# Nine instead of eleven column blocks multiplied during a nearest-neighbour search

### What does this kernel compute?

```python
# layer 0
A0 = a*A + (1-a)*I;  x1 = layernorm(x + relu((A0 @ x) / A0.sum(1) @ W.T + b))
# layer 1
d  = A.sum(1)**-0.5
z  = leaky_relu((d * (A @ (d * x1))) @ W1 + b1, 0.1)
S  = exp(-sqrt(max(|zi|^2 + |zj|^2 - 2 zi.zj, 0) + 1e-10) / 2), the 4 largest of each row kept
A2 = S + A;  d2 = A2.sum(1)**-0.5
y  = layernorm(x1 + (d2 * (A2 @ (d2 * x1))) @ W2 + b2)
```

### What does the change do?

The search multiplies nine column blocks (groups of 1, 2, 2, 1, 3) instead of eleven, and the late part seven instead of five; 28 steps instead of 20 come after the last scores. The sizes of the pieces in which the late columns' rows come back from DRAM follow. The last tile's rows are stored inside the tail's order of SyncE instead of behind it, and its weights stand one step earlier in GpSimd's order. In the last epilogue, eps is added to the variance by VectorE instead of GpSimd, and rstd is applied 14 steps behind the block's start instead of 6 to 9.

```diff
-    EARLY = [[0], [1, 2], [3, 4], [5, 6, 7], [8, 9, 10]]
-    LATE = list(range(11, NB))
+    EARLY = [[0], [1, 2], [3, 4], [5], [6, 7, 8]]
+    LATE = list(range(9, NB))
-    E0, E1, E2 = 28, 6, 18
+    E0, E1, E2 = 28, 6, 19
-    AT2 = [2, 2, 3, 3, 4, 4, 5, 5, 5, 5, 6, 6, 6, 6, 8, 8, 9, 9]
+    AT2 = [2, 2, 3, 3, 4, 4, 5, 5, 6, 6, 7, 7, 8, 8, 9, 14, 14, 14, 14]
-    FROM, SECOND, G_SECOND, TAIL = 7 * JC, 14 * JC + 5, G1 + 2 * NB, 20
+    FROM, SECOND, G_SECOND, TAIL = 7 * JC, 14 * JC + 5, G1 + 2 * NB, 28
...
-            PARTS = [(44, 48), (48, 52), (52, 60), (60, NT)]
+            PARTS = [(36, 40), (40, 48), (48, 60), (60, NT)]
...
-            save_v3_tile(NT - 1)
-            for s in range(2):
-                sp.wait_ge(v3_out[s], 16 * (NT // 2))
-            load_v3(XP - 1)
+                if n == 10:
+                    save_v3_tile(NT - 1)
+                if n == 16:
+                    for s in range(2):
+                        sp.wait_ge(v3_out[s], 16 * (NT // 2))
+                    load_v3(XP - 1)
...
-            save_ue(len(RUNS) - 1)
             load_res(0)
             for k in range(CHE, len(chunks)):
+                if k == CHE + 4:
+                    save_ue(len(RUNS) - 1)
...
-                    if START2[b] + 10 == 2 * k:
+                    if START2[b] + 16 == 2 * k:
                         save_out(b)
...
-                if n == 9:
+                if n == 8:
                     weigh_a(NT - 1)
                     weigh_b(NT - 1)
...
+            def find_rstd2(b):
+                pool.wait_ge(ep2, E2 * b + 15)
+                nc.gpsimd.tensor_tensor(rstd, var4, minus_half, ALU.pow).then_inc(rstd_done, 1)
...
-                        find_rstd(ep2, E2 * (b - 2) + 14, NB + b - 2)
+                        find_rstd2(b - 2)
...
+                elif n < 14:
+                    norm(ep2, base, n, 6, None, y2)
+                elif n == 14:
+                    dve.wait_ge(ep2, base + 14)
+                    wait(dve, rstd_done, NB + b)
+                    nc.vector.tensor_scalar(var4, aggr[:, :, 1], EPS, None, ALU.add).then_inc(ep2, 1)
                 else:
-                    norm(ep2, base, n, 6, NB + b + 1, y2)
+                    t = n - 15
+                    dve.wait_ge(rstd_done, NB + b + 1)
+                    nc.vector.tensor_scalar(y2[:, t, :], y2[:, t, :], aggr[:, t, 0:1], rstd[:, t:t + 1],
+                                            ALU.subtract, ALU.mult).then_inc(ep2, 1)
...
-                    if first[2, b] + 1 + 2 * t == g:
+                    if first[2, b] + 1 + 3 * t == g:
                         weighted(b * TI + t)
```

More of the change, by code:

```diff
@@ L585, in _ @@
                     if b > 1 and t == 3:
-                        find_rstd(ep2, E2 * (b - 2) + 14, NB + b - 2)
+                        find_rstd2(b - 2)
                     gather(b * TI + t)
-            find_rstd(ep2, E2 * (NB - 2) + 14, 2 * NB - 2)
-            find_rstd(ep2, E2 * (NB - 1) + 14, 2 * NB - 1)
+            find_rstd2(NB - 2)
+            find_rstd2(NB - 1)
         @block.scalar
@@ L762, in split_v2 @@
                 c = LATE[n]
-                act.wait_ge(v3n_in[[0, 1, 2, 2, 3][n]], 16)
+                act.wait_ge(v3n_in[[0, 1, 1, 2, 2, 2, 3][n]], 16)
                 nc.scalar.activation(v_hi[:, c * TI:(c + 1) * TI, :], sc[0][:, c * TI:(c + 1) * TI, :],
@@ L779, in _ @@
                     scale_x1(NT - 1)
-                if n >= 16:
-                    split_v2(n - 16)
+                if n >= 22:
+                    split_v2(n - 22)
             for g in range(GE, G2):
@@ L786, in _ @@
                     save_ue(len(RUNS) - 1)
-                if g == GE + 2:
-                    split_v2(4)
+                if g == GE + 4:
+                    split_v2(6)
         @block.vector
@@ L990, in _ @@
                 if g < GE:
-                    if g - tail[0] >= 16:
-                        split_v2(g - tail[0] - 16)
+                    if g - tail[0] >= 22:
+                        split_v2(g - tail[0] - 22)
                     continue
-                if g == GE + 2:
-                    split_v2(4)
+                if g == GE + 4:
+                    split_v2(6)
                 b = (g - GE) // (2 * len(LATE))
                 for t in range(TI):
-                    if first[2, b] + 1 + 2 * t == g:
+                    if first[2, b] + 1 + 3 * t == g:
                         weighted(b * TI + t)
@@ L1005, in _ @@
                             epilogue2(b, n)
+            for n in range(E2):
+                if START2[NB - 2] + AT2[n] >= G2:
+                    epilogue2(NB - 2, n)
             add_part(NB - 1)
```

### What does the profiler show before the change?

How to read it: one execution, slowest core, us unless ns; L and a number is a source line. 1 busy time by engine, 2 the same in 40 slices (tenths; PEclk the granted TensorE clock), 3 DMA queues, 4 the chain that set the end, 5 groups by cost and what they waited for, 6 DMA issues and landing times.

```text
span 3945.3 us, 49961 instructions
## 1 busy us (share of the span) xinstructions
PE 3693.2 (94%) x18242; PEld 3017.1 (76%) x18242; DVE 2885.9 (73%) x2322; ACT 2614.1 (66%) x3028; POOL 2077.6 (53%) x1503
## 2 busy tenths in 40 slices
PE   6889999999999999999998999999999999967887
PEld 5777778888888888777776788888888888746665
DVE  5777777666666665788887987778777787846776
ACT  5776666666666555577766788888878777743443
POOL 3444444434433333100001578888888888858886
PEclk8999999999999999999999999999999999988988
DMA  9999999999999999888980345555544545566775
GB/s 328 386 378 369 371 364 360 348 343 346 341 328 318 313 306 299 314 325 329 346 328 19 111 151 187 187 185 187 183 174 176 174 175 173 191 242 239 281 266 206
DMA packets 359683, 1050.08 MB, mean 266 GB/s; under 512 B 29232, under 2 KB 81904, under 8 KB 309264
## 3 DMA queue, kind: packets, MB, share of 16 engines
q1 hardware_dynamic: 277520, 761.63, 57.4%
q10 hardware_dynamic: 73728, 268.47, 17.2%
q0 software_dynamic: 8192, 16.79, 1.3%
HBM read 740.75 MB, written 306.02 MB: 265 GB/s over the span
## 4 chain that ended last, share of the span: by engine, by line
PE 66%; POOL 10%; DMA 8%; DVE 7%; issue 4%; ACT 3%; SPq 1%; POOLq 0%; DVEq 0%; ACTq 0%
PE acc L1039 10%; PE t_ps L1025 10%; PE acc L1041 9%; PE acc L1040 9%; POOL sc L577 8%; PE t_ps L1141 5%; PE t_ps L1143 5%; PE t_ps L1142 5%; PE t_ps L1150 4%; DMA a_nat<-in_adj_dram 4%; DMA a_nat<-at_scratch 3%; DVE a_lo L796 3%; PE x_ps L1049 3%; PE x_ps L1047 3%; PE x_ps L1048 3%
## 5 line engine op out<-in xcount | busy, mean ns | idle before, releaser
L603 ACT ACTIVATE a_hi<-a_nat 128x1024 fp32r<-128x1024 f32 x784 | 826.9, 1058 | 484.1 <-PE acc L1041 368.6
L466 POOL TENSOR_TENSOR fold<-a_nat 128x1024 f32<-128x1024 f32 x256 | 617.9, 2414 | 966.9 <-DVE rparts L802 942.8
L796 DVE TENSOR_TENSOR a_lo<-t_ps,a_hi 128x1024 fp32r<-128x1024 f32 x512 | 625.0, 1222 | 540.0 <-ACT a_hi L603 539.7
L528 POOL TENSOR_TENSOR a_lo<-a_nat,a_hi 128x1024 fp32r<-128x1024 f32 x342 | 822.9, 2409 | 195.6 <-ACT a_hi L603 192.3
L1039 PE MATMUL acc<-a_hi,v_hi 128*128 128x512 f32 x1888 | 815.8, 432 | 103.0 <-DVE a_lo L796 97.2
L609 ACT ACTIVATE a_t<-t_ps 128x1024 f32<-128x1024 f32 x512 | 526.3, 1028 | 568.5 <-PE t_ps L1025 416.9
L1041 PE MATMUL acc<-a_lo,v_hi 128*128 128x512 f32 x1888 | 753.2, 399 | 0.0
L1040 PE MATMUL acc<-a_hi,v_lo 128*128 128x512 f32 x1888 | 749.7, 397 | 0.0
L981 DVE MAX8 rparts<-sc 128x8 f32<-128x8192 f32 x64 | 556.4, 8693 | 261.6 <-ACT sc L728 261.6
L728 ACT ACTIVATE sc<-t_ps 128x1024 f32<-128x1024 f32 x512 | 524.3, 1026 | 200.2 <-PE t_ps L1150 143.3
L796 DVE TENSOR_TENSOR a_lo<-a_nat,a_hi 128x1024 fp32r<-128x1024 f32 x442 | 536.5, 1222 | 121.6 <-ACT a_hi L603 116.2
(11 more groups left out here) (109 smaller groups left out, 4710.9 us busy)
## 6 DMA issues: line engine op xcount, KB each, us to landing
a_nat<-at_scratch SPq DMA_DIRECT2D x392, 1024.0 KB, 5.1
a_nat<-in_adj_dram SPq DMA_DIRECT2D x256, 1024.0 KB, 9.7
at_scratch<-a_t ACTq DMA_DIRECT2D x512, 512.0 KB, 6.8
u_scratch<-u_sb SPq DMA_DIRECT2D x95, 256.0 KB, 2.0
y<-u_scratch SPq DMA_DIRECT2D x64, 256.0 KB, 2.7
term<-in_x_dram SPq DMA_DIRECT2D x16, 256.0 KB, 11.4
x_scratch<-y SPq DMA_DIRECT2D x16, 256.0 KB, 9.7
term<-x_scratch SPq DMA_DIRECT2D x64, 64.0 KB, 1.7
```

The source lines that it names most:

```text
L466: nc.gpsimd.tensor_tensor(fold[k % 2][:, :, :], a_nat[slot_of[k]][:, :, 0:IB // 2], a_nat[slot_of[k]][:, :, IB // 2:IB], ALU.add).then_inc ...
L528: nc.gpsimd.tensor_tensor(a_lo[split_of[g]][:, :, :], a_nat[slot_of[g // 2]][:, 2 * (g % 2):2 * (g % 2) + 2, :], a_hi[split_of[g]][:, :, : ...
L603: nc.scalar.activation(a_hi[split_of[g]][:, :, :], src, ACT.Copy).then_inc(hi_done, 1)
L796: nc.vector.tensor_tensor(a_lo[split_of[g]][:, :, :], src, a_hi[split_of[g]][:, :, :], ALU.subtract).then_inc(lo_done, 1)
```

### What were the times without the change?

| | before |
|---|---|
| time, median of 3 | 3960.55 us (3959.9 to 3962.01) |
| the profiled execution's own time | 3947.14 us |
| its span in the profile | 3945.3 us |
| TensorE matmuls busy | 3693.2 us (94%) |
| VectorE busy | 2885.9 us (73%) |
| ScalarE busy | 2614.1 us (66%) |
| GpSimd busy | 2077.6 us (53%) |
| mean granted TensorE clock | 0.979 |

### What was expected?

TensorE was taken to set the pace of the search and GpSimd's gathers that of the late part before the change; -98.8 + 42 + 11 - 15, about -61 us, gave 3900 us, range 3866 to 3938.

### Faster or slower?

Change in run time: -1.4%.

| | before | after |
|---|---|---|
| time, median of 4 runs | 3960.23 us (3957.33 to 3962.01) | 3904.11 us (3894.02 to 3916.91) |
| ratio to before, 95% interval | | 0.9861 (0.9836 to 0.9885) |
| span of the profiled execution | 3945.3 us | 3892.2 us |
| VectorE busy | 2885.9 us | 2979.6 us |
| GpSimd busy | 2077.6 us | 1917.5 us |

What follows compares the result with a forecast made beforehand.

Steps and rivals of the forecast that it cites:

- The 98.8 us of the search: Search: 72 steps of six matmuls, 1.37 us each, leave TensorE's work ahead of the last tile, 98.8 us less.
- new tile time of about 20 us: Search: after the change a tile takes near 20 us, still above VectorE's 17.4.
- The 42 us given back by slower row blocks: Late part: 28 us a block with two more chunks, 16 x 2.6 = 42 us given back.
- the 25.4: Late part before the change: GpSimd's gathers, 317.3 + 89.2 us almost without a gap, make 25.4 us a row block.
- the 22.9 of the forecast: Late part: VectorE's work a block with two more chunks, 18.0 + 4 x 1.216 = 22.9 us.
- TensorE's 26.6 us of work a block: Late part: 83.08% of 25.4 us plus 24 matmuls at 0.229 us make 26.6 us a block.
- The 11 us of the longer tail: Tail behind the search: eight more steps give back 11 us.
- the 15 us saved by orders and epilogue: Variance on VectorE, later rstd and earlier store of the last tile's rows save some 15 us of waits.
- The waits for rstd: Late part: VectorE waits 95.3 us for rstd behind the gathers; moving variance and rstd is part of some 15 us saved.
- The way to the other side: Late part: if chunk supply sets it, a block takes 35.6 us, 163 us are given back, time about 4020 us.

### Why was the prediction right?

The forecast was 3900 us from a sum of -98.8 + 42 + 11 - 15; measured were 3904.11 us, against 3960.23 before. The mechanism held, work moved out of a saturated stage into one with slack, but that the sum came so near is in part luck: between the profiled executions the row blocks gave back 5.4 us less than the 42, and the handover from the search to them 12.5 us more than the 11 - 15. The main cause is the work taken out of the search: while tiles are searched TensorE is busy without a gap, and the change moves 72 steps of six matmuls from ahead of the last tile to behind it. With only the columns moved the kernel took 3920.03 us against 3956.94, and in its trace the search ended at 3354.2 us instead of 3455.0.

**The 98.8 us of the search** (72 steps at 1.37 us): the search ended 98.1 us earlier in the whole change and 100.8 with the columns alone; from the first to the last of the 64 searches both took 1242.5 us instead of 1343.0, 100.5 less. Two things had to hold. TensorE had to set the pace: 875 matmuls filled 200.00 of 200.00 us. And VectorE's 17.4 us of search a tile had to stay below the new tile time of about 20 us (19.7 on the mean, 1242.5 over 63): its idle time before the searches shrank from 261.6 to 160.8 us over the 64 tiles and didn't vanish.

**The 42 us given back by slower row blocks** (28 us a block instead of 25.4): a block went from 26.5 to 28.9 us, 36.6 us over the 15 from the first projection to the last. Both levels were about 1 us low, as the 25.4 counted the gathers' busy and idle time alone, while GpSimd's own work on rstd lies between them (17.0 + 4.8 us over the 16 blocks, 1.4 each); the difference was 2.4 where the forecast had 2.6. The reason given, that several engines come close to one another and three buffers don't let all of them run full, fits the traces. The DMA engines rose from 0.75 to 0.92, and loading only half of each late chunk gave 3881.74 us and 27.6 us a block. Leaving out two of the six matmuls of each late step gave 3900.38 us, not clearly less than the 3904.11 of the change. So the loads hold the late part, by 1.3 us a block; whether through the DMA engines or through the three buffers isn't shown. Behind the loads, at 27.6 us, stands VectorE with 23.2 us of work a block, near the 22.9 of the forecast, and 4.2 us of waits at the block's turn, which the forecast had no term for. The step at fault in the detail was TensorE's 26.6 us of work a block, read from a window in which its clock was granted 0.91 on the mean: with half the bytes it was busy 319.18 of 350 us at clock 1.00, 25.2 us of a block of 27.6.

The Trainium skill ("HBM Reference", Specifications (TRN2)) says that a core streaming alone measures about 425 GB/s, limited by its 16 DMA engines. The late part moves 322 GB/s with them 0.92 busy, so this mixture of 1 MB loads, gathers of 512-byte rows and small stores stays well below that figure, and the measured share decides that little is left.

**The 11 us of the longer tail and the 15 us saved by orders and epilogue** (net -4): the stretch from the last search to the first projection (of the first row block) became 8.5 us longer, 81.7 to 90.2. The 15 were given without a working and came near: with the earlier store and weights of the last tile and the new epilogue alone the kernel took 3944.41 us against 3956.94, 12.5 less, and on top of the columns they are worth 3920.03 - 3904.11 = 16 us. But the tail with seven late columns cost more than the 11: with the old orders that stretch took 105.4 us, 23.7 more than before, and with the new orders in both, 90.2 against 73.2 us, 17.0 more. The term of the tail was mis-sized: eight steps were priced at TensorE's 1.37 us, while a tail step waits for its chunk, its copy and its subtraction (TensorE was busy only 33.03 of the 50 us behind the search). GpSimd, too, waited 29.9 us there for the tail's partial sums ahead of its first gather, which began 50.1 us behind the search (3406.97 less 3356.9) where it began 45.9 us behind it before (3500.94 less 3455.0), although the store of the last tile's rows was issued at 3371.8 us.

**The waits for rstd** were counted as a small saving, not as 95.3 us, since gathers followed one another all along the chain of waits. That held: in the kernel before a stretch of the chain from 3600 to 3652 us was filled by gathers (80.4%), issue time and GpSimd's rstd, and eps on VectorE and a later rstd took 1.9 us off 15 blocks when the columns stayed, though the waits fell only to 72.1 us. In the change they are 8.0 us. (Before the change rstd was applied 8 and 9 steps behind a block's start, not 6 to 9.)

**The way to the other side**, a chunk that keeps its 5.1 us and a time of about 4020 us, fell: the late part of the change takes 28.9 us for seven chunks, 4.1 us each. The pace before came from the gathers, which filled the chain, and not from the loads.

### What carries over to other kernels?

When work can lie in two stages, price its removal by the engine that is busy without a gap in the first, and its arrival by every engine of the second in turn: busy time of a cycle plus what is added, against the cycle. Here 64 steps of 1.37 us, 88 us of TensorE's time, and eight more in the tail lengthened what comes behind the search by 67.9 us with the columns moved alone and by 45.0 with the new orders too, because all its engines but GpSimd had slack there. Once the loads and the rest stand within 1.3 us of each other, as now, such a move should have little left to fill; that wasn't tried. A wait on a slow engine's queue is worth nothing as long as that engine sets the pace anyway, so ask what stands behind the pacemaker before counting waits as gain.

### What was not expected?

In the late part of the kernel before TensorE had idle stretches, and its granted clock was 0.88 between 3500 and 3850 us; with seven columns there it was 1.00 in the same stretch, and leaving out a third of the late matmuls brought it back to 0.89. The two levels are 1.2 and 2.4 GHz, and a projection (eight matmuls) shows them: 1.13 us at the higher, 2.05 us at the lower, in the execution with half the bytes and fewer matmuls, where the mean was 0.88. So part of TensorE's added work was paid by a faster clock, and part of the work left out was lost to a slower one.

With the columns moved alone the blocks took nearly the same pace (29.4 us, 441.1 over 15, against 28.9) by another chain: gathers (52.6% of it from 3600 to 3700 us), rstd queued behind them on GpSimd, VectorE waiting for it, TensorE adding the picked rows (14.3%), and then the next gather, which needs those buffers. Two different rings gave block times within 2% of each other.

The four runs of the kernel after scatter more (3894.02 to 3916.91 us) than the four of the kernel before beside them (3957.33 to 3962.01), but 17 runs of the kernel before beside the experiments lie as far apart (3946.8 to 3970.25 us), so that is no property of the change. Part of the scatter arises ahead of the search, whose start differs by up to 10.2 us between the profiled executions; why it does wasn't looked into.
